# Moving a second shared chunk into the close, and splitting weights on another engine

## The chip, the cores and the metric

One core of one Trainium2 chip runs the kernel. The metric is the device time of one execution in microseconds (us). Engines are named as in the profile: PE multiplies matrices (PEld is its weight load), DVE, ACT and POOL are the vector, scalar and general engines, SP starts DMAs.

## The reference

An input of 2048 tokens x 512 goes through an attention layer and a layer norm; the change does not touch those. What follows works on the normed `x`:

```
s   = sigmoid(x @ gate.T)                     # 16 experts
idx = 4 best experts of the 2 best groups by s + bias;  w = s[idx] / sum(s[idx])
y   = sum over the 4 picks:  w * ((silu(x @ w1[e]) * (x @ w3[e])) @ w2[e])
z   = (silu(x @ sw1) * (x @ sw3)) @ sw2       # shared part, width 2 x 352
out = layernorm(x + y + z)
```

## The kernel before

Attention leaves the normed `x` in SBUF as `acc`, 16 tiles of 128 tokens. The rest has three stages, each a block of its own, so that all five engines must finish one stage before any begins the next.

All products are made in three matmuls of split numbers (`three_products`: low times high, high times low, high times high). So each weight is split after its load: a `_high` copy rounds it, a `_low` subtraction keeps the rest. A set of weights (one expert, or one half of the shared part) has 4352 columns and comes in four quarters of 1088, through the one buffer `staged`; a quarter is loaded again only when its low part is out. Split weights lie in a ring of four slots (`ring_hi`, `ring_lo`; `whi`, `wlo` inside the stages).

**Front** (`front`). First the gate phase: for 4 chunks of 512 tokens PE turns `x` (`gate_turn`), ACT copies it, PE forms the logits, DVE copies these (L1335). ACT rounds quarters of the shared weights between (L1217), POOL subtracts (`piece_low`, L1271). Then DVE runs the routing: a long chain of small steps from L1339, each waiting for the one before, until `slots` (L1398). In the middle it needs PE's counts (`counts`, L1170 to L1175), which stand in PE's order behind the fourth block of chunk 0. Beside it the shared part runs for `EARLY` = 3 of the 4 chunks. A chunk has 6 blocks `m` of its hidden width; a block is `up` (two groups of 12 matmuls, into `b_u1` and `b_u3`), a silu on ACT (L1244), the product `hidden`, its rounding (L1257) and subtraction `hidden_low`, and `down` (12 matmuls). POOL does the elementwise work of blocks 0 to 3, DVE that of all others, the first of them in DVE's order behind `slots`. When `slots` is there, POOL scatters `x` into the experts' tiles in DRAM: 64 indirect DMAs (L1288), with a wait for landing after each 8. DVE adds a chunk's result to `acc` (`add_shared`) only after that chunk is scattered. SP loads the first routed tile (L1089) once all is scattered.

**Routed** (`routed`). PE loops over about 75 tiles of 128 slots, expert by expert. POOL alone splits the weights of experts 1 to 15, and then the two shared sets again, as slots of the ring come free. Nothing of the loop is touched.

**Close** (`combine`). PE makes the fourth chunk's shared part (turns L1682, all six `up`s with two banks each in turn, then all `down`s). For each of 16 tiles `n` POOL gathers 4 rows a token out of DRAM (L1741, four buffers `got`), DVE adds them with their weights (picks, L1789), takes the moments (L1794 to L1798), POOL the power (L1749), DVE `less_mean` (L1763), ACT norms (L1721), SP stores. DVE does one block of the late chunk behind the picks of each of tiles 1 to 6; the chunk is added to tiles 12 to 15 ahead of their picks (L1783).

Of the kernel before, what the change touches and what calls it, by code (L numbers as in the profile page):

```python
# [16 lines left out]
P = 128  # L17
# [29 lines left out]
EARLY = NCH - 1  # L47
# [6 lines left out]
def hb_rows(b):  # L54
    return min(P, INTER - b * P)
# [863 lines left out]
def feed_forward(nc, t, bank, acc, ident, xs, ys, zeroed, sb_in, sem_in):  # L919
# [9 lines left out]
    with whole:  # L929
# [16 lines left out]
        routed(nc, t, bank, ident, xs, ys, tile_expert, first_tile, x, x_in, ring_hi, ring_lo, staged, s_piece, sb, sem)  # L946
        combine(nc, t, bank, acc, ident, ys, slots, pick_w, mv, rstd, neghalf, stats, ring_hi, ring_lo, staged, sb, sem)
# [25 lines left out]
def front(nc, t, bank, acc, ident, xs, zeroed, slots, pick_w, tile_expert, first_tile, neghalf, x, x_in,  # L973
# [8 lines left out]
    with st:  # L982
# [86 lines left out]
        with nc.Block() as block:  # L1069
            @block.sync  # L1070
            def _(sp):
# [136 lines left out]
            def _(act):  # L1208
# [16 lines left out]
                for i in range(NCH * KC):  # L1225
                    gate_raw(i)
                    if i >= 7 and i % 2:
                        piece_high(done)
                        done += 1
                for k in range(KC):  # L1230
                    x_high(0, k)
# [3 lines left out]
                while done < 2 * QUARTERS:  # L1235
                    piece_high(done)
                    done += 1
# [29 lines left out]
            def _(pool):  # L1267
                def piece_low(i):
                    s, cols = piece(i)
                    pool.wait_ge(s_whi, i + 1)  # L1270
                    pool.tensor_tensor(wlo[:, s, cols], staged[:, cols], whi[:, s, cols].bitcast(F32),  # L1271
                                       ALU.subtract).then_inc(s_wlo, 1)

                pool.memset(neghalf[:, :], -0.5)
                for i in range(2 * QUARTERS):
                    piece_low(i)
                for m in range(POOL_BLOCKS):
                    hidden(pool, m)
                    hidden_low(pool, m)
                    piece_low(2 * QUARTERS + m)  # L1280
                for i in range(2 * QUARTERS + POOL_BLOCKS, PIECES):
                    piece_low(i)
# [14 lines left out]
            def _(dve):  # L1297
# [27 lines left out]

                dve.wait_ge(w_in, 48)
# [71 lines left out]
                dve.tensor_copy(slots[:, :, :], slot4[:, :, :]).then_inc(s_slots, 1)  # L1398

# [52 lines left out]
def routed(nc, t, bank, ident, xs, ys, tile_expert, first_tile, x, x_in, whi, wlo, staged, s_piece, sb, sem):  # L1452

    st = ExitStack()
    with st:
# [15 lines left out]
        LAST = E + NSH - 1  # L1478
# [15 lines left out]
        with nc.Block() as block:  # L1494
            @block.sync
            def _(sp):
                for f in range(2, LAST + 1):
                    for q in range(QUARTERS):
                        sp.wait_ge(s_w, (f - 1) * QUARTERS + q + 1)
                        sp.dma_start(staged[:, quarter(q)], t["wexp"][f, :, quarter(q)]).then_inc(st_in[q], 16)  # L1500

            @block.gpsimd
            def _(pool):

                pool.memset(spare[:, :], 0.0).then_inc(s_w, QUARTERS)
                for f in range(1, LAST + 1):
# [12 lines left out]
                end = first_of(pool, E)  # L1519
                pool.wait_ge(y_out, end * 16 + 16)  # L1520
                pool.wait_ge(x_in, end * 16 + 16)

# [55 lines left out]

            @block.scalar
# [38 lines left out]

            @block.vector
# [26 lines left out]


def combine(nc, t, bank, acc, ident, ys, slots, pick_w, mv, rstd, neghalf, stats, whi, wlo, staged, sb, sem):


    st = ExitStack()
    with st:
        NG = 4
        LAG = 3
        NB = NSH * HB
        LATE = EARLY * TPC
        got = [area[:, half * PICK * HID:(half + 1) * PICK * HID].rearrange("p (k d) -> p k d", k=PICK)
               for area in (whi[:, 3, :].bitcast(F32), staged) for half in range(2)]
        spare_hi = whi[:, 2, :]
        xhi, xlo = (spare_hi[:, j * KC * CH:(j + 1) * KC * CH].rearrange("p (k c) -> p k c", k=KC) for j in range(2))  # L1660
        hhi, hlo = (wlo[:, j, 0:NB * CH].rearrange("p (b c) -> p b c", b=NB) for j in (2, 3))
        gate = [sb(f"late_gate{i}", [P, CH], F32, st) for i in range(2)]
        hid = [sb("late_hid", [P, CH], F32, st)] * 2
        s_got = [sem(f"got{i}", st) for i in range(NG)]
        s_sum, s_st, s_mv, s_eps, s_pow, s_done, s_store = (sem(x, st) for x in (
            "ln2_sum", "ln2_stats", "ln2_mv", "ln2_eps", "ln2_pow", "ln2_done", "ln2_store"))
        s_xt, s_xhi, s_xlo, s_up, s_silu, s_hid, s_hhi, s_hlo, s_y, s_late = (sem(x, st) for x in (
            "late_xt", "late_xhi", "late_xlo", "late_up", "late_silu", "late_hid", "late_hhi", "late_hlo", "late_y",
            "late_added"))
        s_bias = sem("ln2_bias", st)  # L1670
        b_y = (bank[6], bank[7], bank[0], bank[1])

        def slot(s):
            return (E + s) % RING

        with nc.Block() as block:
            @block.tensor
            def _(pe):
                for k in range(KC):
                    wait_for(pe, s_xlo, k - 1)  # L1680
                    for i in range(TPC):
                        mm = pe.transpose(bank[k % 2][:, i * P:(i + 1) * P], acc[:, LATE + i, k * P:(k + 1) * P],  # L1682
                                          ident[:, :])
                    mm.then_inc(s_xt, 1)
                pe.wait_ge(s_xlo, KC)
                for q in range(NB):
                    s, b = divmod(q, HB)
                    rows = hb_rows(b)
                    wait_for(pe, s_hid, q - 1)
                    for w in range(2):  # L1690
                        for k in range(KC):
                            at = w13_cols(w, k)[0] + b * P
                            mm = three_products(pe, bank[2 + 2 * w + q % 2][0:rows, :],
                                                (whi[:, slot(s), at:at + rows], wlo[:, slot(s), at:at + rows]),
                                                (xhi[:, k, :], xlo[:, k, :]), k == 0, k == KC - 1)
                    mm.then_inc(s_up, 1)
                pe.wait_ge(s_hlo, NB)
                for i in range(TPC):
                    cols = slice(i * P, (i + 1) * P)
                    for q in range(NB):  # L1700
                        s, b = divmod(q, HB)
                        rows = hb_rows(b)
                        lo_, hi_ = w2_cols(b)
                        mm = three_products(pe, b_y[i][:, :], (hhi[0:rows, q, cols], hlo[0:rows, q, cols]),
                                            (whi[0:rows, slot(s), lo_:hi_], wlo[0:rows, slot(s), lo_:hi_]),
                                            q == 0, q == NB - 1)
                    mm.then_inc(s_y, 1)

            @block.scalar
            def _(act):  # L1710
                for k in range(KC):
                    act.wait_ge(s_xt, k + 1)
                    act.copy(xhi[:, k, :], bank[k % 2][:, :]).then_inc(s_xhi, 1)
                def silu(q):
                    rows = hb_rows(q % HB)
                    act.wait_ge(s_up, q + 1)
                    act.activation(gate[q % 2][0:rows, :], bank[2 + q % 2][0:rows, :], ACT.Silu).then_inc(s_silu, 1)

                def normed(n):
                    act.wait_ge(s_bias, n + 1)  # L1720
                    act.activation(acc[:, n, :], acc[:, n, :], ACT.Identity, bias=mv[:, n, 1:2],  # L1721
                                   scale=rstd[:, n:n + 1]).then_inc(s_done, 1)

                silu(0)
                for q in range(NB):
                    rows = hb_rows(q % HB)
                    act.wait_ge(s_hid, q + 1)
                    act.copy(hhi[0:rows, q, :], hid[q % 2][0:rows, :]).then_inc(s_hhi, 1)
                    if q + 1 < NB:
                        silu(q + 1)  # L1730
                    normed(q)
                for n in range(NB, NT):
                    normed(n)
# [128 lines left out]
```

## Time and profile before

| | us |
|---|---|
| median of 3 runs (lowest, highest) | 2264.8 (2263.96, 2266.87) |
| profiled execution, span | 2263.1 |
| PE busy over the span | 2140.0 (95%) |
| DVE, ACT, POOL busy | 1452.2, 1188.6, 1399.8 |
| mean granted clock of PE | 0.975 |
| stretch of the front | about 1424 to 1623 |
| stretch of the routed loop | about 1623 to 2147 |
| stretch of the close | about 2147 to 2263.1 |

The span runs from the first to the last instruction of one profiled execution. No other time of that execution is given; the median of the runs lies 1.7 us above its span. All starts are in us from the beginning of the span.

### The profile page before, as it was taken

How to read it: one execution, taken by the hardware profiler on the slowest of the kernel's cores; microseconds unless marked ns; L12 is line 12 of the kernel's file. 1: busy time of each engine (PE TensorE's matmuls, PEld its weight loads, DVE VectorE, ACT ScalarE, POOL GpSimd, SP SyncE). 2: the span in 40 equal slices, each digit the busy share in tenths (PEclk: the TensorE clock that was granted, in tenths of full speed). 3: DMA queues.
4: the chain of work that ended last, by engine and by line, in shares of the span. 5: the costliest groups of instructions: out<-in, count | busy, mean ns of one | idle time of the engine just before them, and what ended most of it. 6: DMA issues, size and time to landing. Idle time of an engine off the chain costs nothing. (4 is left out here: it accounts for less than half of the span.)

```text
span 2263.1 us, 43209 instructions
## 1 busy us (share of the span) xinstructions
PE 2140.0 (95%) x13185; PEld 1954.5 (86%) x13186; DVE 1452.2 (64%) x4574; ACT 1188.6 (53%) x3946; POOL 1399.8 (62%) x1963
## 2 busy tenths in 40 slices
PE   6899999999999999999999999899999999989972
PEld 3799999999999999999999998477799999988852
DVE  5688888888888888888888888464222222222276
ACT  2567767667767666766766767521133333322221
POOL 2787667767767767766766766466542202687576
PEclk8999999999999999999999999999999999999986
DMA  5600530000000000000000000434353323566366
GB/s 151 210 22 20 173 131 21 4 22 23 3 21 22 15 9 22 15 8 22 16 8 22 2 1 1 122 110 159 126 164 116 112 84 122 174 195 201 117 192 181
DMA packets 88026, 177.50 MB, mean 78 GB/s; under 512 B 11616, under 2 KB 40992, under 8 KB 87712
## 3 DMA queue, kind: packets, MB, share of 16 engines
q1 hardware_dynamic: 54224, 100.92, 14.7%
q10 hardware_dynamic: 23328, 40.73, 5.4%
q0 software_dynamic: 10288, 33.58, 4.7%
q8 instruction: 92, 1.51, 0.3%
q14 instruction: 94, 0.77, 0.1%
HBM read 108.06 MB, written 67.13 MB: 77 GB/s over the span
## 5 line engine op out<-in xcount | busy, mean ns | idle before, releaser
L957 PE MATMUL bank<-whi,xT_lo 128*128 128x384 f32 x1024 | 366.8, 358 | 4.3 <-PEq L180 3.2
L959 PE MATMUL bank<-whi,xT_hi 128*128 128x384 f32 x1024 | 345.1, 337 | 0.0
L958 PE MATMUL bank<-wlo,xT_hi 128*128 128x384 f32 x1024 | 345.1, 337 | 0.0
L810 POOL TENSOR_TENSOR cross<-nat,rope_tables 128x128 f32<-128x128 f32 x256 | 111.5, 436 | 364.2 <-DVE nat L659 364.2
L736 ACT COPY probT<-bank 128x128 f32<-128x128 f32 (+3 forms) x256 | 109.1, 426 | 302.8 <-PE bank L571 302.7
L1629 DVE TENSOR_TENSOR shlo<-bank,shhi 128x256 fp32r<-128x256 f32 x76 | 32.3, 425 | 287.4 <-ACT shhi L1595 287.4
L957 PE MATMUL bank<-ring_hi,xslo 128*128 128x352 f32 x600 | 202.3, 337 | 10.5 <-issue 9.1
L672 DVE SCALAR_TENSOR_TENSOR prob<-taken,prob 128x32 f32<-128x32 f32 (+15 forms) x256 | 206.1, 805 | 0.9 <-ACT prob L747 0.8
L957 PEld LDWEIGHTS bank<-whi,xT_lo 128*128 128x128 f32 x1024 | 193.4, 189 | 4.9 <-issue 3.5
L959 PE MATMUL bank<-ring_hi,xshi 128*128 128x352 f32 x600 | 194.6, 324 | 0.0
L958 PE MATMUL bank<-ring_lo,xshi 128*128 128x352 f32 x600 | 194.1, 323 | 0.0
L958 PEld LDWEIGHTS bank<-wlo,xT_hi 128*128 128x128 f32 x1024 | 194.0, 189 | 0.0
L959 PEld LDWEIGHTS bank<-whi,xT_hi 128*128 128x128 f32 x1024 | 193.1, 189 | 0.0
L659 DVE TENSOR_TENSOR nat<-bank,bqk 128x256 f32<-128x256 f32 x256 | 108.8, 425 | 131.1 <-PE bank L959 128.8
L745 ACT ACTIVATE prob<-prob,nbias,rstd 128x256 f32<-128x256 f32 (+1 forms) x256 | 152.0, 594 | 77.6 <-DVE nbias L652 72.1
L601 PE MATMUL bank<-probT,cv 128*128 128x128 f32 x1280 | 185.9, 276 | 4.0 <-ACT probT L738 4.0
L819 POOL TENSOR_TENSOR rstd<-ssq,half 128x2 f32<-128x2 f32 x256 | 187.6, 733 | 0.0
L622 DVE TENSOR_TENSOR acc<-acc,bank 128x512 f32<-128x512 f32 x256 | 172.2, 673 | 18.0 <-PE bank L959 17.5
L811 POOL TENSOR_TENSOR roped<-nat,rope_tables 128x256 f32<-128x256 f32 x256 | 183.4, 717 | 0.0
L1516 POOL TENSOR_TENSOR ring_lo<-staged,ring_hi 128x1088 fp32r<-128x1088 f32 x68 | 172.0, 2529 | 5.5
L601 PEld LDWEIGHTS bank<-probT,cv 128*128 128x128 f32 x1280 | 163.6, 192 | 4.7 <-ACT probT L738 4.7
L769 ACT ACTIVATE junk<-nat 128x129 bf16<-128x129 f32 x512 | 158.1, 320 | 0.1
(270 smaller groups left out, 6414.7 us busy)
## 6 DMA issues: line engine op xcount, KB each, us to landing
staged<-in_wexp SPq DMA_DIRECT2D x80, 544.0 KB, 4.0
slots_in<-zeros SPq DMA_DIRECT2D x41, 512.0 KB, 6.3
xslot<-slots_in ACTq DMA_DIRECT2D x76, 256.0 KB, 2.7
slots_out<-yslot ACTq DMA_DIRECT2D x76, 256.0 KB, 2.1
wraw<-in_wh SPq DMA_DIRECT2D x16, 768.0 KB, 4.2
slots_out<-zeros SPq DMA_DIRECT2D x9, 512.0 KB, 6.5
acc<-in_x SPq DMA_DIRECT2D x4, 1024.0 KB, 12.1
wo<-in_Wo SPq DMA_DIRECT2D x16, 256.0 KB, 2.6
```

Of the source, the lines that this page charges most:

```text
L601: mm = pe.matmul(b_ctx[:, 0:P], val, pt, start=(m == 0), stop=(m == len(parts) - 1))
L622: dve.tensor_tensor(acc[:, a.tile, :], acc[:, a.tile, :], b_out[:, :], ALU.add).then_inc(s_acc, 1)
L672: dve.scalar_tensor_tensor(ps, taken[:, 0:w], TAKEN / 2, ps, ALU.is_ge, ALU.mult, accum_out=total[:, a.slot, 0:1]).then_inc(s_total, 1)
L745: act.activation(pl, pl, ACT.Exp, bias=nbias[:, a.slot, 1:2], scale=scale, accum_out=total[:, a.slot, 1:2])
L769: act.activation(junk[:, g, 0:P + 1], nat[:, a.two, g, 0:P + 1], ACT.Square, scale=factor, accum_out=ssq[:, a.slot, g:g + 1]).then_inc(s_s ...
L810: pool.tensor_tensor(cross[:, :, :], nat[:, a.two, :, 0:2 * ROT], sin, ALU.mult).then_inc(s_mult, 1)
L811: pool.tensor_tensor(roped[:, a.two, :, :], nat[:, a.two, :, 0:P], cos, ALU.mult).then_inc(s_mult, 1)
L819: pool.tensor_tensor(rstd[:, a.slot, :], ssq[:, a.slot, :], half[:, :], ALU.pow).then_inc(s_rstd, 1)
L957: pe.matmul(out, wl_, xh_, start=first, stop=False)
L958: pe.matmul(out, wh_, xl_, start=False, stop=False)
L959: return pe.matmul(out, wh_, xh_, start=False, stop=last)
L1516: pool.tensor_tensor(wlo[:, f % RING, quarter(q)], staged[:, quarter(q)], whi[:, f % RING, quarter(q)].bitcast(F32), ALU.subtract).then_in ...
```

## The change

Five edits. `EARLY` goes from 3 to 2, so the front makes chunks 0 and 1 of the shared part and the close makes chunks 2 and 3. `piece_low` moves from POOL to DVE: two quarters behind each of the first three logit copies, two behind the turned `x`, the last four behind `slots`. ACT rounds quarters from the fourth turned `x` on; SP loads the small tables ahead of the first four quarters. `routed` and `combine` become one block. The close has six gather buffers, and its two chunks are laid out as the front's are: one bank for each `up`, `down` one block behind.

```diff
-EARLY = NCH - 1
+EARLY = NCH - 2
 # front, SP
                 sp.dma_start(gateT[:, :, :], ...)
-                for i in range(QUARTERS):
-                    load_piece(i)
                 (ebias, tri, ramp)
+                for i in range(QUARTERS):
+                    load_piece(i)
 # front, ACT
                     gate_raw(i)
-                    if i >= 7 and i % 2:
+                    if i >= 3 and i % 2:
                         piece_high(done)
 (what is left of the first 8 comes before x_high(0, k), not behind the sigmoid)
 # front, POOL: every piece_low(i) is removed
 # front, DVE
                     dve.tensor_copy(logitT[:, :], bank[2 + c % 2][0:E, :]).then_inc(s_lgc, 1)
+                    if c + 1 < NCH:
+                        piece_low(2 * c)
+                        piece_low(2 * c + 1)
                 for k in range(KC):
                     x_low(0, k)
+                piece_low(2 * QUARTERS - 2)
+                piece_low(2 * QUARTERS - 1)
...
                 dve.tensor_copy(slots[:, :, :], slot4[:, :, :]).then_inc(s_slots, 1)
+                for i in range(2 * QUARTERS, PIECES):
+                    piece_low(i)
 # routed_and_close, PE behind down(end)
+                for k in range(KC):
+                    late_turn(0, k)
+                for c in range(LCH):
+                    late_up(c, 0)
+                    for q in range(1, NB):
+                        late_up(c, q)
+                        more = q == NB - 1 and c + 1 < LCH
+                        if more:
+                            late_turn(c + 1, 0)
+                            late_turn(c + 1, 1)
+                        late_down(c, q - 1)
+                        if more:
+                            late_turn(c + 1, 2)
+                            late_turn(c + 1, 3)
+                    late_down(c, NB - 1)
 # late_up: group w=0 waits for silu(m-1), group w=1 waits for hid(m-1) on DVE
 # POOL: y_out, x_in and s_w waited for, then gather(n) and power(n-3) as before, NG = 6
 # ACT: normed(n) five tiles behind; DVE:
+                for n in range(NT):
+                    for m in block_after(n):      # m = 0,1,2 | 3,4,5 | 6,7,8 | 9,10,11 at n = 0,1,2 | 4,5,6 | 8,9,10 | 12,13,14
+                        late_block(m)
+                    picks(n)
+                    if n < NT - TPC:
+                        moments(n)
+                        if n >= LAG:
+                            less_mean(n - LAG)
+                left = NT - TPC - LAG
+                for n in range(NT - TPC, NT):
+                    dve.wait_ge(s_sum, PICK * (n + 1))
+                    late_add(n - LATE)
+                    moments(n)
+                    less_mean(left)
+                    left += 1
+                for n in range(left, NT):
+                    less_mean(n)
```

`late_block(m)` waits for silu and `b_u3`, makes the product, waits for ACT's rounding, subtracts; in block 5 it also makes the low parts of the next chunk's turned `x`, behind block 6 it adds chunk 2's result to tiles 8 to 11. (The comment on `m` is not in the code; the list is `block_after` written out.)

## Rows read from the trace of the kernel before

**Rows 1.** The windows view by stage: window, length, busy and instructions by engine, PEclk, DMA, GB/s

```profile
1424.00:1623.00 199.00, 189.17 (x840) 137.24 (x840) 90.26 (x155) 55.59 (x85) 106.05 (x86) 0.97 0.38 132
...
2147.00:2263.00 116.00, 59.58 (x234) 45.06 (x232) 78.15 (x148) 22.89 (x33) 78.64 (x80) 0.75 0.63 184
```

**Rows 2.** The windows view, two stretches of 5 us after a change of stage

```profile
1625.00:1630.00 5.00, 4.75 (x21) 4.67 (x22) 0.47 (x2) 1.00 (x3) 4.92 (x3) 0.66 0.53 162
...
2150.00:2155.00 5.00, 3.30 (x15) 2.79 (x16) 1.38 (x2) 1.38 (x3) 2.47 (x3) 0.50 0.23 65
```

**Rows 3.** The timeline of PE in the front: start, length, what, idle before

```profile
1492.29 0.55 PE L1175 MATMUL bank<-pickedb,trib 128*128 128x16 bf16 x16
...
1504.30 0.48 PE L957 MATMUL bank<-ring_hi,ring_lo 128*96 128x512 f32 x1 [0.26 <-DVE raw L1060]
...
1530.08 0.47 PE L957 MATMUL bank<-ring_hi,ring_lo 128*128 128x512 f32 x1 [4.33 <-DVE acc L1428]
...
1623.22 0.63 PE L1530 MATMUL bank<-ident,xslot 128*128 128x128 f32 x4 [1.05 <-PEq L1069]
```

**Rows 4.** The timeline of ACT in the front, three silus of shared blocks

```profile
1562.43 0.59 ACT L1244 ACTIVATE raw<-bank 96x512 f32<-96x512 f32 x1 [4.12 <-PE bank L959]
...
1575.24 0.60 ACT L1244 ACTIVATE raw<-bank 128x512 f32<-128x512 f32 x1 [4.95 <-PE bank L959]
...
1614.01 0.59 ACT L1244 ACTIVATE raw<-bank 96x512 f32<-96x512 f32 x1 [4.12 <-PE bank L959]
```

**Rows 5.** The timeline of DVE in the front

```profile
1455.57 2.48 DVE L1323 TENSOR_TENSOR ring_hi<-bank,ring_hi 128x512 fp32r<-128x512 f32 x4 [0.52 <-ACT ring_hi L1222]
...
1459.84 2.51 DVE L1347 TENSOR_TENSOR work<-gbest 128x48 f32<-128x48 f32 x1
...
1474.49 0.21 DVE L1352 TENSOR_TENSOR grank<-grank,work 128x48 f32<-128x48 f32 x1
...
1496.62 0.42 DVE L1383 TENSOR_TENSOR pickedb<-bank,texp 128x256 bf16<-128x256 f32 x1
...
1503.45 0.20 DVE L1398 CAST slots<-slot 128x64 uint32<-128x64 f32 x1
```

**Rows 6.** The timeline of POOL in the front

```profile
1459.77 7.53 POOL L1271 TENSOR_TENSOR ring_lo<-staged,ring_hi 128x1088 fp32r<-128x1088 f32 x3 [4.38 <-ACT ring_hi L1217]
...
1504.57 1.14 POOL L1288 DMA_INDIRECT slots_in<-acc,slots  x1 [9.19 <-DVE slots L1398]
```

**Rows 7.** The timeline of SP, the first routed tile's load

```profile
1606.35 0.33 SPq L1089 DMA_DIRECT2D xslot<-slots_in  x1
```

**Rows 8.** The timeline of PE around the start of the close

```profile
2144.13 0.50 PE L957 MATMUL bank<-ring_hi,shlo 128*128 x1 [2.47 <-DVE shlo L1632]
...
2156.83 0.50 PE L957 MATMUL bank<-ring_hi,ring_lo 128*128 128x512 f32 x1 [1.40 <-DVE ring_hi L1778]
```

**Rows 9.** The timeline of DVE in the close

```profile
2168.89 0.68 DVE L1770 TENSOR_TENSOR late_hid<-late_gate,bank 128x512 f32<-128x512 f32 x1
...
2170.86 0.68 DVE L1794 BATCH_NORM_STATS2 stats<-acc 128x6 f32<-128x512 f32 x1
...
2250.86 0.69 DVE L1794 BATCH_NORM_STATS2 stats<-acc 128x6 f32<-128x512 f32 x1
...
2251.95 0.68 DVE L1783 TENSOR_TENSOR acc<-acc,bank 128x512 f32<-128x512 f32 x1
...
2252.66 3.12 DVE L1789 SCALAR_TENSOR_TENSOR acc<-staged,pick_w,acc 128x512 f32<-128x512 f32 x4
...
2255.82 0.69 DVE L1794 BATCH_NORM_STATS2 stats<-acc 128x6 f32<-128x512 f32 x1
```

**Rows 10.** The timeline of POOL in the close, first and last of 64 gathers

```profile
2151.92 1.09 POOL L1741 DMA_INDIRECT ring_hi<-slots_out,slots  x1 [27.80 <-POOLq L1494]
...
2245.28 1.01 POOL L1741 DMA_INDIRECT staged<-slots_out,slots  x1 [0.30 <-issue]
```

**Rows 11.** The timeline of ACT at the end

```profile
2257.02 1.57 ACT L1721 ACTIVATE acc<-acc,mv,rstd 128x512 f32<-128x512 f32 x2 [4.14 <-DVE mv L1763]
```

More of the change, by code:

```diff
@@ L945, in feed_forward @@
               ring_hi, ring_lo, staged, s_piece, sb, sem)
[L946 to L947 removed]
+        routed_and_close(nc, t, bank, acc, ident, xs, ys, tile_expert, first_tile, x, x_in, slots, pick_w, mv, rstd, neghalf,
+                         stats, ring_hi, ring_lo, staged, s_piece, sb, sem)
 def quarter(q):
@@ L1226, in _ @@
                     gate_raw(i)
-                    if i >= 7 and i % 2:
+                    if i >= 3 and i % 2:
                         piece_high(done)
                         done += 1
+                while done < 2 * QUARTERS:
+                    piece_high(done)
+                    done += 1
                 for k in range(KC):
@@ L1324, in x_low, with piece_low @@
                                       ALU.subtract).then_inc(s_xlo, 1)
+                def piece_low(i):
+                    s, cols = piece(i)
+                    dve.wait_ge(s_whi, i + 1)
+                    dve.tensor_tensor(wlo[:, s, cols], staged[:, cols], whi[:, s, cols].bitcast(F32),
+                                      ALU.subtract).then_inc(s_wlo, 1)
                 dve.wait_ge(w_in, 48)
@@ L1449, in _, with routed_and_close @@
                 add_shared(EARLY - 1)
-def routed(nc, t, bank, ident, xs, ys, tile_expert, first_tile, x, x_in, whi, wlo, staged, s_piece, sb, sem):
+def routed_and_close(nc, t, bank, acc, ident, xs, ys, tile_expert, first_tile, x, x_in, slots, pick_w, mv, rstd, neghalf,
+                     stats, whi, wlo, staged, s_piece, sb, sem):
+    NB = NSH * HB
+    LATE = EARLY * TPC
+    LCH = NCH - EARLY
+    NG = 6
+    LAG = 3
     st = ExitStack()
@@ L1496, in _ @@
             def _(sp):
-                for f in range(2, LAST + 1):
+                for f in range(2, SHARED + 1):
                     for q in range(QUARTERS):
@@ L1505, in _ @@
                 pool.memset(spare[:, :], 0.0).then_inc(s_w, QUARTERS)
-                for f in range(1, LAST + 1):
+                for f in range(1, SHARED + 1):
                     if f >= RING:
@@ L1519, in _, with gather, power @@
                 end = first_of(pool, E)
+                pool.wait_ge(s_w, (SHARED + 1) * QUARTERS)
                 pool.wait_ge(y_out, end * 16 + 16)
                 pool.wait_ge(x_in, end * 16 + 16)
+                pool.tensor_tensor(spare[:, 0:1], spare[:, 1:2], spare[:, 1:2], ALU.add)
+                def gather(n):
+                    if n >= NG:
+                        pool.wait_ge(s_sum, PICK * (n - NG + 1))
+                    for k in range(PICK):
+                        pool.indirect_dma_start(got[n % NG][:, k, :], None, ys[:, :],
+                                                bass.IndirectOffsetOnAxis(ap=slots[:, n, k:k + 1], axis=0),
+                                                bounds_check=MAXT * P - 1, oob_is_err=False).then_inc(s_got[n % NG], 16)
+                    if n:
+                        pool.wait_ge(s_got[(n - 1) % NG], 16 * PICK * ((n - 1) // NG + 1))
+                def power(n):
+                    pool.wait_ge(s_eps, n + 1)
+                    pool.tensor_tensor(rstd[:, n:n + 1], rstd[:, n:n + 1], neghalf[:, :], ALU.pow).then_inc(s_pow, 1)
+                for n in range(NT):
+                    gather(n)
+                    if n >= LAG:
+                        power(n - LAG)
+                for n in range(NT - LAG, NT):
+                    power(n)
             @block.tensor
@@ L1577, in _, with late_turn, late_up @@
                 down(end)
+                def late_turn(c, k):
+                    i = c * KC + k
+                    if i == 0:
+                        pe.wait_ge(s_xlo, end)
+                    wait_for(pe, c_xlo, i - 1)
+                    for j in range(TPC):
+                        mm = pe.transpose(bank[i % 2][:, j * P:(j + 1) * P], acc[:, LATE + c * TPC + j, k * P:(k + 1) * P],
+                                          ident[:, :])
+                    mm.then_inc(c_xt, 1)
+                def late_up(c, q):
+                    m = c * NB + q
+                    s, b = divmod(q, HB)
+                    rows = hb_rows(b)
+                    if q == 0:
+                        pe.wait_ge(c_xlo, (c + 1) * KC)
+                    if c == 0 and b == 0:
+                        pe.wait_ge(s_w, (E + s + 1) * QUARTERS)
+                    wait_for(pe, c_silu, m)
+                    for w, dst, done in ((0, b_u1, c_u1), (1, b_u3, c_u3)):
+                        if w:
+                            wait_for(pe, c_hid, m)
+                        for k in range(KC):
+                            at = w13_cols(w, k)[0] + b * P
+                            mm = three_products(pe, dst[0:rows, :],
+                                                (whi[:, slot(s), at:at + rows], wlo[:, slot(s), at:at + rows]),
+                                                (cxhi[:, k, :], cxlo[:, k, :]), k == 0, k == KC - 1)
+                        mm.then_inc(done, 1)
@@ new lines, in late_down @@
+                def late_down(c, q):
+                    m = c * NB + q
+                    s, b = divmod(q, HB)
+                    rows = hb_rows(b)
+                    lo_, hi_ = w2_cols(b)
+                    pe.wait_ge(c_hlo, m + 1)
+                    if m == 0:
+                        pe.wait_ge(s_y, end)
+                    for i in range(TPC):
+                        if q == 0:
+                            wait_for(pe, c_added, (c - 1) * TPC + i + 1)
+                        cols = slice(i * P, (i + 1) * P)
+                        mm = three_products(pe, b_y[i][:, :], (chhi[0:rows, m % 2, cols], chlo[0:rows, m % 2, cols]),
+                                            (whi[0:rows, slot(s), lo_:hi_], wlo[0:rows, slot(s), lo_:hi_]),
+                                            q == 0, q == NB - 1)
+                        if q == NB - 1:
+                            mm.then_inc(c_y, 1)
+                    if q < NB - 1:
+                        mm.then_inc(c_dn, 1)
@@ new lines, in _ @@
+                for k in range(KC):
+                    late_turn(0, k)
[12 more added lines that the diff above has]
+                    late_down(c, NB - 1)
@@ L1617, in _, with late_x_high, normed @@
                 y_store(end)
+                def late_x_high(c, k):
+                    i = c * KC + k
+                    act.wait_ge(c_xt, i + 1)
+                    wait_for(act, c_u3, c * NB)
+                    act.copy(cxhi[:, k, :], bank[i % 2][:, :]).then_inc(c_xhi, 1)
+                def normed(n):
+                    act.wait_ge(s_bias, n + 1)
+                    act.activation(acc[:, n, :], acc[:, n, :], ACT.Identity, bias=mv[:, n, 1:2],
+                                   scale=rstd[:, n:n + 1]).then_inc(s_done, 1)
+                for k in range(KC):
+                    late_x_high(0, k)
+                left = 0
+                for n in range(NT):
+                    for m in block_after(n):
+                        c, q = divmod(m, NB)
+                        rows = rows_of(m)
+                        more = q == NB - 1 and c + 1 < LCH
+                        wait_for(act, c_hid, m - 1)
+                        act.wait_ge(c_u1, m + 1)
+                        act.activation(cgate[m % 2][0:rows, :], b_u1[0:rows, :], ACT.Silu).then_inc(c_silu, 1)
+                        if more:
+                            late_x_high(c + 1, 0)
+                            late_x_high(c + 1, 1)
+                        act.wait_ge(c_hid, m + 1)
+                        if q == 1:
+                            wait_for(act, c_y, c * TPC)
+                        else:
+                            wait_for(act, c_dn, c * (NB - 1) + max(q - 1, 0))
+                        act.copy(chhi[0:rows, m % 2, :], chid[0:rows, :]).then_inc(c_hhi, 1)
+                        if more:
+                            late_x_high(c + 1, 2)
+                            late_x_high(c + 1, 3)
+                    while left <= n - LAG - 2:
+                        normed(left)
+                        left += 1
+                while left < NT:
+                    normed(left)
+                    left += 1
             @block.vector
@@ new lines, in late_x_low, with late_block @@
+                def late_x_low(c, k):
+                    i = c * KC + k
+                    dve.wait_ge(c_xhi, i + 1)
+                    dve.tensor_tensor(cxlo[:, k, :], bank[i % 2][:, :], cxhi[:, k, :].bitcast(F32),
+                                      ALU.subtract).then_inc(c_xlo, 1)
+                def late_block(m):
+                    c, q = divmod(m, NB)
+                    rows = rows_of(m)
+                    more = q == NB - 1 and c + 1 < LCH
+                    dve.wait_ge(c_silu, m + 1)
+                    dve.wait_ge(c_u3, m + 1)
+                    wait_for(dve, c_hlo, m)
+                    dve.tensor_tensor(chid[0:rows, :], cgate[m % 2][0:rows, :], b_u3[0:rows, :],
+                                      ALU.mult).then_inc(c_hid, 1)
+                    if more:
+                        late_x_low(c + 1, 0)
+                        late_x_low(c + 1, 1)
+                    dve.wait_ge(c_hhi, m + 1)
+                    dve.tensor_tensor(chlo[0:rows, m % 2, :], chid[0:rows, :], chhi[0:rows, m % 2, :].bitcast(F32),
+                                      ALU.subtract).then_inc(c_hlo, 1)
+                    if more:
+                        late_x_low(c + 1, 2)
+                        late_x_low(c + 1, 3)
+                    if c and q == 0:
+                        for i in range(TPC):
+                            late_add((c - 1) * TPC + i)
@@ L1785, in _, with late_add, picks @@
+                def late_add(i):
+                    dve.wait_ge(c_y, i + 1)
+                    dve.tensor_tensor(acc[:, LATE + i, :], acc[:, LATE + i, :], b_y[i % TPC][:, :],
+                                      ALU.add).then_inc(c_added, 1)
+                def picks(n):
+                    if LATE <= n < NT - TPC:
+                        dve.wait_ge(c_added, n - LATE + 1)
                     dve.wait_ge(s_got[n % NG], 16 * PICK * (n // NG + 1))
```

185 lines of the change are left out of this document (38 added, 147 removed).

## The prediction

> **What bounds the kernel now.** I read the page's slices first: PE is busy nine tenths or more nearly everywhere except in the last five slices. So the question is what PE waits for at the edges of the stages. The windows by stage come next [rows 1]. Of the front's 199 us PE is busy 189.2, of the close's 116 only 59.6. The front is bound by PE, the close by something else. The timeline of POOL in the close shows what: 64 gathers stand from 2151.9 to 2246.3 with no gap but the powers [rows 10], 6.05 us a tile once the powers have begun. DVE then needs until 2257.6, ACT and the last stores until 2263.1. A chunk of shared work on PE is 51.6 us. This follows from the silus of ACT: from the last block of chunk 1 to the first of chunk 2 12.8 us, from there to the last of chunk 2 38.8 us [rows 4]. The idea of the change can be read from this: 51.6 us of PE go from a stage that PE bounds to one in which it has 56 us free. What matters is what takes PE's place on both sides.
>
> **The front: the scatter takes PE's place.** Without chunk 2, PE would be ready for the routed loop at about 1567 (first silu of chunk 2 at 1575.2, less 2.8 for its first group, less 1.9 for the turns that fall away, less the 3.5 gained below). But the loop needs all of the scatter. From POOL's first scatter at 1504.57 [rows 6] to SP's load of the first tile at 1606.35 [rows 7] are 101.8 us, and nothing in them waits for PE. So only the start of the scatter counts.
>
> That start hangs on `slots`. In the chain up to it DVE was held up by POOL: a step on 48 columns took 2.51 us while POOL did three quarters in 7.53 us [rows 5, 6], and the same kind of step took 0.21 later [rows 5]. I go through the chain step by step and put the undisturbed length of its like for each long one. This gives some 24 us too much in 45, of which POOL's eight remaining block operations (about 1.3 each) can bring back at most 10. DVE pays for this: two subtractions of 1088 columns stand ahead of the chain. DVE's four of 512 columns took 2.48 [rows 5], so 1.3 each; as bounds I take 1.1 (ACT's copy of the same piece, L1217) and 2.5 (POOL's, a third of 7.53). The chain starts 2 us later (at most 4) and could end 12 to 22 us earlier.
>
> It doesn't, because of PE's counts. They stand behind block 3 and ended at 1492.84 [rows 3]; without two short waits of 0.3 on POOL and DVE they end at 1492.3. DVE came to them only at 1496.62 and had `slots` at 1503.65 [rows 5], 7.03 us later. Now DVE waits for the counts instead: `slots` at 1492.3 + 7.0 = 1499.3, the first scatter 0.9 behind it as before, at 1500.2. That is 4.3 us earlier, whatever becomes of the rest of the chain. The first tile is loaded at 1602.0, landed 2.7 later (the page's figure for that load), and PE begins the loop at 1604.7 instead of 1623.22 [rows 3]: **18.5 us** gained of the 51.6.
>
> What else is edited in the front, at no cost. The first six `piece_low` stand between logit copies that come 4 to 6 us apart, two of them need 2.6; the quarters loaded behind the tables are wanted by ACT only at 1432.5, and the first should be there at 1432 (issue about 1428.4, landing 3.7). ACT's two extra roundings lie in its waits of 1 us for PE; if that cover fails PE loses 1 us in the gate phase, and so does the scatter. The last four `piece_low` stand behind `slots`, 5.2 us (4.4 to 10). Block 4's product on DVE is queued behind them, and PE's next group behind that product: PE began it at 1504.30 [rows 3], now at 1505 (to 1510). PE waited 4.33 us at 1530.08 for chunk 0's addition, which waits for the scatter [rows 3]; with the scatter 4.3 earlier this wait is gone. Either way PE is done 30 us before 1604.7.
>
> PE idles for 37 us there. The clock in the 5 us around the loop's start was already at 0.66 of full [rows 2], that is, part of them at 1.2 GHz; I add 0.5 us (0 to 2) for a start from rest. Sum of the front: **-18.0 us**.
>
> Here a rule of the Trainium skill speaks against the change. SBUF — State Buffer, "Who interferes with whom", says that DVE and POOL share a pair of ports that one holds for a whole instruction, and that POOL's descriptors for an indirect DMA can wait on it. The row of 2.51 us agrees with the first half. If it also held for `piece_low` against the scatter, the four behind `slots` would push it by their whole 5.2 us, and the front would gain 13. By the same section a `tensor_tensor` takes only the read side, which the descriptors (a write) don't need, and the gain stays 18. The first scatter, beside DVE's two operations of block 4, took 1.14 where most took 0.97 [rows 6].
>
> **The routed loop** is moved as a whole. POOL begins its weights with the block, as before, and then waits for slots that PE frees.
>
> **The close: PE takes POOL's place.** I count in the old clock, as if the loop had not moved; its last `down` begins at 2144.13 [rows 8]. Without a new block PE can turn at 2147.6 instead of 2151.2. But ACT comes from storing the last tile (about 2149.0), and then four copies and subtractions follow one by one; the first group began at 2156.83 [rows 8] and now begins at 2153.6. The clock was at 0.50 there [rows 2], so I add 0.8: 2154.4, and block 0's second group is out at 2160.0 (two groups of 2.8).
>
> PE then needs 51.6 + 38.8 = 90.4 us to block 11's second group, if nobody holds it: 2250.4. DVE is the one that could. In each tile with a block it does the block, 1.97 us (2168.89 to 2170.86), picks, 3.16 (2252.66 to 2255.82), and moments, 1.09 (2250.86 to 2251.95) [rows 9]: 6.2 us against PE's 8.35 for a block (36 matmuls). In every fourth tile it has no block, 4.25. Laid out one after the other, DVE reaches its product 2 us late at block 3, 2 late at 6, 5 late at 7, 2.5 late at 8, 5 late at 9, 1 late at 10. PE has 5.6 us of other work each time (`down` of the block before and the next first group), only 2.8 at block 6. So the lags are covered; for what is left I add 0.8: 2251.2. DVE's whole load from 2160 to the last picks is 12 x 1.97 + 16 x 3.16 + 12 x 1.09 + 5 for the turned `x` and the additions of chunk 2, 92 us, and would end at 2252: it is not the bound, but near. POOL is: its gathers end at about 2246 and land before 2250, ahead of DVE's need at 2256. Six buffers instead of four let it run ahead, and that is all they give.
>
> Then comes a tail longer than before. Block 11: 2253.2. Picks of tiles 14 and 15 behind it: 2259.5. Addition (0.71) and moments (1.09) of tiles 12, 13 and 14: 2264.9. Addition of tile 15: its moments begin at 2265.6, where they began at 2255.82 [rows 9]. From there 7.3 us to the end as before, 2272.9. ACT norms tiles 12 to 15 in one go, since `less_mean(12)` comes only behind tile 15's moments; two took 1.57 [rows 11], so the last ends 4.2 behind the moments' start and not 2.8: +1.4. Four stores of 256 KB in 3 us instead of two: +0.7 (0 to 2). The end is at 2275.0 in the old clock: **+11.9 us**.
>
> **Sum.** 2263.1 - 18.0 + 11.9 = 2257.0 for the span; the median of the runs was 1.7 above the span, so **2258.7**.
>
> **Rivals.** (a) The scatter starts no earlier, or runs slower: descriptors held up by DVE, or a gate phase made longer by the new order of loads. For it: DVE gets 12 pieces of work in just this stretch. Against: POOL's scatters vary little. It costs the 4.3 us and up to 2 more: 2263 to 2265. (b) Slower: the close moves in lockstep. Before, each `up` had a bank of its own in turn; now the next second group must wait for DVE's product, and DVE is strictly in order. If PE's cover is not there (the lags reach it whole), the lags add up to 2 + 2 + 5 + 2.5 + 5 + 1 = 17.5 us and the time is 2276; it is slower than before as soon as PE's waits in the close pass 6 us, measurably from 10. Against it: in the front the same layout ran at 8.35 a block without a wait. (c) More is gained: the longer scatters shrink (64 took 1.01 on average, most 0.97: 2.6 us), the late turns lose nothing to the clock, DVE's tail overlaps better: 6 us together, 2252. (d) PE and not the scatter ends the new front, or the scatter is done by 1570: the full 51.6 would count, 2225. The scatter's 101.8 us speak against it.
>
> **How the numbers follow.** A change of 0.2% (4.5 us) is about what a measurement of this kernel can tell. Forecast 0.50, between 2254 and 2262; (a) 0.20; (b) 0.15; (c) 0.12; (d) 0.03. Faster by over 0.2% is below 2260.3: most of the forecast (0.42), (c), (d) and a little of (a), 0.59. Within 0.2%: the rest of the forecast and most of (a), 0.22. Slower: (b) and the end of (a), 0.19. The range reaches from the low end of (c) into (b): 2248 to 2271.
>
> **What would show it.** In the profile of the changed kernel: DVE's L1347 to L1352 at 0.2 us each; DVE idle ahead of L1383 for PE's counts; the first scatter 4 us earlier; PE idle for some 35 us ahead of the first routed turn, released by the scatter or the tile's load; the loop 524 us long as before. In the close: PE all but full for 100 us, DVE waiting for PE at most blocks, POOL waiting for sums or moments. The forecast is wrong if `slots` doesn't wait for the counts, if the scatter takes other than 100 us, or if PE's waits in the close sum to more than 5 us.

## The result, and the profile after

The changed kernel takes 2259.83 us (median of 17 runs, 2256.1 to 2261.32) against 2263.96 for the kernel before (17 runs beside them): a ratio of 0.9982, 95% interval 0.9976 to 0.9989, so 4 us faster. The span of its profile is 2259.2.

The windows by stage, to be read against [rows 1] (window, length, busy and instructions by engine, PEclk, DMA, GB/s):

```profile
1424.00:1607.00 183.00, 136.16 (x608) 95.49 (x608) 70.62 (x146) 44.98 (x67) 75.48 (x73) 0.86 0.40 144
2130.00:2260.00 130.00, 110.67 (x473) 86.86 (x473) 90.22 (x168) 30.93 (x49) 81.60 (x81) 0.91 0.56 164
```

The front is 16 us shorter, and PE is idle in 47 of its 183 us. The close is longer, and PE is busy in 111 of 130 us. The bounds have changed places as forecast. These are the lengths from mark to mark, from the timelines of both kernels. The last column is the change that was forecast:

| from mark to mark, us | before | changed | change forecast |
|---|---|---|---|
| start to the gate phase's first turn | 1425.5 | 1424.1 | 0 |
| to POOL's first scatter | 79.1 | 74.9 | -4.3 |
| to SP's load of the first tile | 101.8 | 102.6 | 0 |
| to PE's first turn of the loop | 16.9 | 5.8 | -14.2 |
| to PE's last routed `down` | 520.9 | 522.7 | +0.5 |
| to the end | 119.0 | 129.2 | +11.9 |

DVE in the front of the changed kernel (timeline: start, length, what, idle before and what ended it), to be read against [rows 5]:

```profile
1457.13 2.48 DVE L1318 TENSOR_TENSOR ring_lo<-staged,ring_hi 128x1088 fp32r<-128x1088 f32 x2
1460.63 0.21 DVE L1347 TENSOR_TENSOR work<-gbest 128x48 f32<-128x48 f32 x1
...
1476.25 0.43 DVE L1379 TENSOR_TENSOR runs<-runs 128x256 f32<-128x256 f32 x1
1491.06 0.42 DVE L1383 TENSOR_TENSOR pickedb<-bank,texp 128x256 bf16<-128x256 f32 x1 [14.39 <-PE bank L1175]
...
1497.89 0.20 DVE L1398 CAST slots<-slot 128x64 uint32<-128x64 f32 x1
1498.00 4.89 DVE L1318 TENSOR_TENSOR ring_lo<-staged,ring_hi 128x1088 fp32r<-128x1088 f32 x4
```

The steps that took 2.51 us beside POOL take 0.21. The chain is through with L1379 at 1476.7, 20 us earlier than L1383 began before (12 to 22 were forecast), and then DVE waits 14.39 us for PE's counts (L1175). Those counts, not the chain, set `slots`, as the prediction says. POOL then scatters, and this is the end of the front, to be read against [rows 3, 6, 7]:

```profile
1499.01 1.29 POOL L1277 DMA_INDIRECT slots_in<-acc,slots  x1 [8.04 <-DVE slots L1398]
1500.60 1.95 POOL L1277 DMA_INDIRECT slots_in<-acc,slots  x1 [0.30 <-issue]
...
1513.85 0.97 POOL L1277 DMA_INDIRECT slots_in<-acc,slots  x1 [3.45 <-DMA slots_in<-acc,slots]
...
1598.75 0.97 POOL L1277 DMA_INDIRECT slots_in<-acc,slots  x1 [0.30 <-issue]
```

```profile
1601.57 0.33 SPq L1089 DMA_DIRECT2D xslot<-slots_in  x1
1607.35 1.09 PE L1583 MATMUL bank<-ident,xslot 128*128 128x128 f32 x4 [42.02 <-PEq L1069]
```

PE has been idle for 42.0 us. The scatter has landed when SP starts the load at 1601.6. The load itself needs 2.7 (the figure of the prediction), but the block begins only at 1607.3. The close, to be read against [rows 8, 9, 11]:

```profile
2130.03 0.49 PE L957 MATMUL bank<-ring_hi,shlo 128*128 x1 [2.47 <-DVE shlo L1791]
2138.63 0.80 PE L957 MATMUL bank<-ring_hi,ring_lo 128*128 128x512 f32 x1 [1.40 <-DVE ring_hi L1809]
```

```profile
2147.38 0.69 DVE L1820 TENSOR_TENSOR late_hid<-late_gate,bank 128x512 f32<-128x512 f32 x1 [8.80 <-PE bank L959]
...
2237.84 0.68 DVE L1820 TENSOR_TENSOR late_hid<-late_gate,bank 96x512 f32<-96x512 f32 x1 [2.10 <-PE bank L959]
2239.21 0.69 DVE L1826 TENSOR_TENSOR ring_lo<-late_hid,ring_lo 96x512 fp32r<-96x512 f32 x1 [0.69 <-ACT ring_lo L1767]
2239.82 6.13 DVE L1847 SCALAR_TENSOR_TENSOR acc<-staged,pick_w,acc 128x512 f32<-128x512 f32 x8
2245.86 0.68 DVE L1837 TENSOR_TENSOR acc<-acc,bank 128x512 f32<-128x512 f32 x1
...
2251.97 0.69 DVE L1855 BATCH_NORM_STATS2 stats<-acc 128x6 f32<-128x512 f32 x1
```

From block 0's product (2147.4) to block 11's (2237.8) are 90.5 us. The windows view shows PE busy in all of the 100 us from 2140 to 2240.

### The profile page after: what moved, and what is told of

Its sections match the earlier page's. It is cut to its first block and busy times, and to the rows that moved or that the text cites. A ratio compares the mean times of both kernels' runs of the same rounds, so it can differ in the third digit from the quotient of the medians.

```text
span 2259.2 us, 43212 instructions
## 1 busy us (share of the span) xinstructions
PE 2135.0 (95%) x13185; PEld 1952.6 (86%) x13186; DVE 1444.7 (64%) x4586; ACT 1187.5 (53%) x3946; POOL 1372.4 (61%) x1952
```

## The experiments

Twelve kernels ran, each beside the kernel before. Ratios are to that kernel, with their 95% interval; what is said against the changed kernel compares medians. Marks are counted from the gate phase's first turn, since attention ahead of it varied between 1423.0 and 1426.6 from profile to profile.

**1. The split alone.** The front as changed, with `EARLY = NCH - 1`; the rest as before.

> The kernel before with the front's edits alone (DVE subtracts the pieces, new order of loads and roundings), three chunks early, routed loop and close as before. My theory: the front stays bound by PE, so the earlier scatter is worth only PE's own waits. In the trace of before these are 4.3 us for chunk 0's addition and 0.5 for POOL and DVE; in the changed kernel 1.4 of the first is left and a wait of 1.4 at block 4 is new. So 2 to 4 us faster than before. Rival (the split costs DVE as much as it frees): within 1 us of before, or slower.

Measured: 2261.6 us, ratio 0.9989 (0.9980 to 0.9998), 2 us faster, at the low end of the forecast. Its interval overlaps that of the changed kernel. The first scatter stands at 74.7 instead of 79.1, the loop begins at 195.8 instead of 197.7. With three chunks early PE still ends the front, so little comes of the earlier scatter.

**2. The old front, two chunks early.** The front of before with the changed `EARLY` and the changed rest.

> The changed kernel with the front of before (POOL subtracts the pieces), but only two chunks early; routed loop and close as changed. My theory: the scatter starts 4.2 us later and everything behind it moves along, so 4.2 us slower than the changed kernel, as slow as before or up to 1 us slower. Rival (the start of the scatter is not what sets the front's end): as fast as the changed kernel, 4 us faster than before.

Measured: 2263.6 us, 0.9998 (0.9989 to 1.0007). First scatter at 79.7, loop at 186.5 instead of 183.3. So without the split nothing is left of the gain, though chunk, single block and new close are all in: the chunk's move is worth it only with the earlier scatter.

**3. Three chunks early in the changed kernel.**

```diff
-EARLY = NCH - 2
+EARLY = NCH - 1
```

> The changed kernel with three chunks early and one late, all else as changed. My theory: front as in the kernel with the split alone, 2 to 4 us gained; the close starts 4 us earlier on PE but is bound by the gathers again, and its new tail (additions of four tiles behind the last picks, four norms in a row) costs 6 us or so against before's. Together 0 to 4 us slower than before, so the move of the chunk is worth 4 to 8 us of the change. Rival (the single block and the split carry the gain, not the chunk): as fast as the changed kernel or faster, 4 us or more below before.

Measured: 2266.2 us, 1.0007 (0.9998 to 1.0016), 6 us slower than the changed kernel. The loop begins at 196.0, 12.8 later; the close is 125.0 us against 129.2. That is 6 us more than the close of before (119.0), and all of it stands behind the last picks: these end 111.7 us behind the last `down` in both kernels, and the end is 13.3 us further on here and 7.3 in the kernel before. What stands there is the new tail, the additions and moments of four tiles in a row. POOL's 64 gathers took longer too, from first start to last 97.5 us instead of 93.4; why is not shown.

**4. Routed loop and close in two blocks**, else as changed.

> The changed kernel with the routed loop and the close in two blocks again, all else as changed. My theory: PE begins to turn at the new block's entry and not 0.1 us behind its last product; by the two traces it starts its first group 12.7 us behind the start of its last routed product instead of 8.6, and PE bounds the close, so 3 to 4.5 us slower than the changed kernel, about as slow as before. Rival (ACT's and DVE's chain sets the start, or the clock takes it back): under 1.5 us.

Measured: 2263.3 us, 0.9996 (0.9987 to 1.0005), about 3 us slower than the changed kernel, though the two intervals overlap a little. The trace shows what decides it, PE's first late group:

```profile
2129.05 0.49 PE L957 MATMUL bank<-ring_hi,shlo 128*128 x1 [2.47 <-DVE shlo L1660]
2136.08 1.94 PE L1712 MATMUL bank<-ident,acc 128*128 128x128 f32 x8 [3.53 <-PEq L1520]
2141.79 0.50 PE L957 MATMUL bank<-ring_hi,ring_lo 128*128 128x512 f32 x1 [1.40 <-DVE ring_hi L1817]
2147.72 0.69 DVE L1828 TENSOR_TENSOR late_hid<-late_gate,bank 128x512 f32<-128x512 f32 x1 [5.99 <-PE bank L959]
```

From the last `down` to that group are 12.7 us here and 8.6 in the changed kernel. But in the changed kernel the group ran at half clock (1.2 GHz, 0.63 us a matmul at 2139.2 to 2143.9), here at full. Block 0's product stands 18.7 us behind the last `down` against 17.3: of 4.1 us the clock took back 2.8 in this profile. It does not always. In the profiles of experiments 5 and 8 the merged close had its first group at full clock, and its whole length was 126.8 and 125.7 us instead of 129.2, with the same instructions. Of the eleven profiles with a merged close four had the first group at half clock for most of its length or all of it (the changed kernel and experiments 2, 9 and 12). This may be a part of the scatter between runs.

**5. The counts earlier.**

```diff
-                        if c == 0 and q == 3:
+                        if c == 0 and q == 1:
                             counts()
```

> The changed kernel with PE's counts behind block 1 of chunk 0 instead of block 3. In the trace of the changed kernel DVE waits 14.4 us for the counts, and PE could make them about 16.5 us earlier (two blocks). My theory: slots and the scatter come 14 us earlier (DVE is ready at 1476.7, the counts then at about 1474), the scatter still sets the end of the front (PE is done 42 us ahead of the loop), so the whole kernel is 13 to 15 us faster than the changed one, about 2246. Rival (the scatter ends at a time of its own, or PE's idle time in front of the loop hides something else): less than 5 us.

Measured: 2252.4 us, 0.9956 (0.9942 to 0.9969). That is 7.4 us by the medians and not 14. `slots` did come 13.6 us earlier (60.4 us behind the mark instead of 74.0), but the first scatter only 6.3 (68.6 instead of 74.9), since POOL had its share of block 3 in front of it, which waits for PE:

```profile
1490.43 1.35 POOL L1057 TENSOR_TENSOR raw<-raw 128x512 f32<-128x512 f32 x1 [4.66 <-ACT raw L1247]
1492.57 1.29 POOL L1066 TENSOR_TENSOR ring_lo<-raw,ring_lo 128x512 fp32r<-128x512 f32 x1 [0.80 <-ACT ring_lo L1257]
1494.03 1.14 POOL L1277 DMA_INDIRECT slots_in<-acc,slots  x1 [0.17 <-issue]
```

**6. The scatter's pause moved.** With two semaphores in turn for even and odd tiles:

```diff
-                    if n % 2:
-                        pool.wait_ge(s_scat[n // TPC], 16 * PICK * (n % TPC + 1))
+                    if n:
+                        m = n - 1
+                        pool.wait_ge(s_scat[m // TPC][m % 2], 16 * PICK * (m % TPC // 2 + 1))
```

> The changed kernel with the scatter's pause moved: POOL waits after each tile for the landing of the tile before (two semaphores in turn), and no longer after each two tiles for both. My theory: the seven pauses of 2.5 to 3.5 us go, 64 scatters at 1.28 us take 82 us instead of 100, the loop starts 17 us earlier, the kernel is 15 to 18 us faster than the changed one, about 2243. Rival (the DMA rings are the limit and the pauses only show it): the scatters get longer by what the pauses gave, under 3 us gained.

Measured: 2244.8 us, 0.9914 (0.9900 to 0.9928), 15 us below the changed kernel. The 64 scatters span 84.3 us instead of 99.7, the loop begins at 167.7 instead of 183.3. The scatter is 15.5 us shorter and the loop begins 15.6 earlier, so the scatter is what ends the front.

**7. Both.**

> Counts behind block 1 and the moved pause together. My theory: the scatter ends near 144 us after the gate phase's start, PE ends its two chunks at 141, so the two are almost even; with 5.8 us of change of block the loop starts near 150 instead of 183. 31 to 34 us faster than the changed kernel, about 2227. Rival (PE becomes the bound first, or waits for the earlier additions): up to 5 us less.

Measured: 2235.5 us, 0.9877 (0.9862 to 0.9892); loop at 159.7. The two gains add up (7.4 and 15.0 alone, 24.3 together); of some 8 us that are missing to the forecast, 7 are those that experiment 5 had shown.

**8 and 9. What the change of block costs.** First the load alone moved into the next block, then SP's waits for the scatter taken away too.

> The changed kernel with SP's load of the first routed tile at the head of the next block instead of the end of the front. It tells what the 5.8 us between that load and the loop's start are, of which the load itself is 2.7. If the change of block waits for the load that is under way, the block changes at about 178.5 us after the gate phase's start and PE starts at 181 to 182. If the change of block takes its time behind POOL's last indirect DMA, the block changes at 183 as before and PE starts at 185 to 186, 2.7 us later than in the changed kernel.

> The changed kernel with SP's load of the first routed tile at the head of the next block and SP's waits for the scatter gone, so that in the last 36 us of the front POOL alone has anything to do. If the 5.8 us of the change of block are POOL's, the next block begins at 183 us after the gate phase's start again. If they are SP's (its queue with a wait or a load late in it), it begins at 178.

Measured: the block began at 183.3 and 183.4, after 183.2 in the changed kernel, each time 7.60 us behind the end of POOL's last scatter, and PE 2.6 to 2.7 later, behind the load. So it is neither the load nor SP. POOL in experiment 9:

```profile
1601.38 0.97 POOL L1274 DMA_INDIRECT slots_in<-acc,slots  x1 [0.30 <-issue]
1609.96 0.10 POOL L1533 MEMSET spare<- 128x2 f32 x1 [7.60 <-POOLq L1069]
```

All other engines had been idle for over 41 us. (One run each: 2259.4 and 2266.2 us.)

**10. POOL with three blocks.** Experiment 7 with `POOL_BLOCKS = 3`.

> The kernel with both edits of the scatter, and POOL doing the elementwise work of blocks 0 to 2 only, DVE that of block 3 too. In the kernel with early counts slots was there at 1485.8, but the first scatter stood at 1494.0 in POOL's queue behind its work for block 3, which waits for PE. My theory: that queue is the next gate; the scatter starts 7 us earlier, at 61 us after the gate phase's start instead of 68.6, the loop at 152 to 153 instead of 159.7, and the kernel is 6 to 8 us faster than the one with both edits, about 2228. Rival (DVE's four pieces and block 3 behind slots hold PE up and PE becomes the bound): under 3 us.

Measured: 2233.0 us, 0.9866 (0.9850 to 0.9883). The first scatter stands at 61.8 instead of 68.6, as forecast, the loop at 155.1 and not 152.5. The medians show less, 2.5 us, with four runs each that spread over 3 to 6 us: by the time alone this is not told from nothing, nor from the rival's "under 3". The rival's cause is not there, since PE was done 16.7 us before the next block began. In the profile 2.2 us of the gain are missing because the 64 scatters took 84.7 us instead of 82.5, all of it in the first eight, which again run beside DVE's four pieces.

**11. The waits in the next block**, on top of 10: POOL ends the front at its last issue, SP waits and loads in the next block.

> The kernel pool3 with the waits for the scatter's landing, and the load of the first tile, moved from the end of the front to SP's start of the next block; POOL ends the front with the issue of its last scatter. Theory A (the 5.8 us of the change of block are POOL's and run from its last issue, so that the landing and they overlap): block entry 2.5 us earlier, the load's 2.7 us behind it, so the loop starts at the same time or 1 us earlier. Theory B (they run from the landing whatever stands in the program): entry as in pool3, the loop 2.7 us later.

Measured: 2232.6 us, 0.9863 (0.9846 to 0.9879), the same as 10. POOL's idle time to the next block fell from 7.58 to 5.55 us, and the loop began at 155.4. Theory A holds: the time runs from POOL's last issue when POOL waits for nothing behind it. With the wait the next block began 5.8 us behind the landing. What the landing gave, the load took.

**12. Four gather buffers** in the changed kernel (`NG = 4`).

> The changed kernel with four gather buffers instead of six. My theory: no difference (within 1 us), since before each gather POOL waits for the moments of three tiles back anyway, and PE bounds the close. Rival (POOL's lead of more than three tiles covers something): 2 us or more slower than the changed kernel.

Measured: 2260.3 us, 0.9981 (0.9971 to 0.9990). No difference that these runs can tell, so the six buffers give nothing measurable here.

The versions of 5, 6, 7, 10 and 11 beat both kernels; 10 and 11, alike, are 31 us faster than before.

## Why the prediction was right, point by point

- **The scatter takes PE's place in the front.** Right, by experiments 5 to 7: each microsecond off the scatter's end is off the loop's start. Its start was forecast 4.3 us earlier by the counts and came 4.2 earlier. PE's wait for chunk 0's addition was said to be gone and was 1.4 us, and a wait of 1.4 at block 4 was new; PE was done long before, so they cost nothing.
- **The scatter's length.** Forecast unchanged; up to SP's load it grew by 0.8. Its first eight took 14.8 us to the ninth's start instead of 13.0, beside DVE's four pieces. In experiment 5, where DVE had ended the pieces before the first scatter, they took 12.6, in experiment 2, where POOL makes the pieces, 12.9, in experiment 1 with the pieces 15.5. The second scatter took 1.94 or 1.95 us in all ten profiles in which the pieces overlap it, and 0.98 or 0.99 in the other four. So the rule of the Trainium skill weighed in the prediction (SBUF — State Buffer, "Who interferes with whom") showed in a small part: by the prediction's full hold it would have been about 5, by the rule that a `tensor_tensor` leaves the descriptors alone 0. That the pieces are the cause is read from these profiles; no run changed them alone.
- **From the scatter to the loop.** This term was mis-sized: 2.7 us for the load, measured 5.8. The step took the change of block for free, since it was 0.3 us behind DVE's last instruction in the kernel before. There POOL's last scatter had ended 18.7 us before the new block, and the time that passes behind POOL's work was hidden; the cover went with the chunk. This is the largest error in the front, 3.1 us.
- **The clock behind PE's idle time.** 0.5 forecast, the loop's length grew by 1.8, nearly all in the first tile (second turn 9.4 us behind the first instead of 7.9). The granted clock was 0.50 from 1606 to 1615 here, behind 42 us of idle time; in the kernel before it was 0.67 to 0.76 from 1625 to 1631, behind 1.05 us.
- **The close.** 11.9 forecast, 10.2 measured. Block 11's product was forecast at 2251.2 in the old clock and stood at 2251.9, tile 15's moments at 2265.6 and 2266.1. DVE's lags were covered, as said: PE had no gap. But DVE was nearer to the bound than the prediction's sign of it, "DVE waiting for PE at most blocks": it waited so at three of twelve. The start was 1.7 us earlier, and the two groups of block 0 took 3.2 us longer than forecast, the first of them at half clock. The error is in the last term, mis-sized by 2.1: from tile 15's moments to the end 9.4 were forecast and 7.3 measured, as before. Not the norms and stores set the end. From ACT's last norm to the end are 4.5 us before and 3.1 after, but from POOL's last power 5.55 and 5.56. So the end goes with POOL, whose last power didn't wait for ACT's four norms; the 1.4 and 0.7 added for those and the stores were to be left out.
- **The sum.** Errors of +3.1, +0.8 and +1.3 stood against -1.7, and 1.4 us of attention that has nothing to do with the change: -3.9 in the profiles where -6.1 was forecast, -4.1 in the medians. That the sum is off by 2 us only, with terms off by 5.2 one way, is luck in part: the mechanism was right, but these sizes were no better known than the whole gain.
- **The rivals.** (a) was not the case: the scatter did start earlier. Experiment 2 shows what it would have cost, all of the gain. What (a) feared, DVE's work beside the scatter, went with a scatter 0.8 to 2.5 us longer than before's in the seven profiles that have the pieces on DVE, the old place of the counts and the old pause. (b) the lockstep did not happen. (c) did not either: the scatters took 1.015 us on average instead of 1.013, and the loop's start lost more to the clock than forecast. (d) was ruled out by the scatter, but experiments 6, 7, 10 and 11 show that most of it was to be had by starting the scatter earlier and shortening it.

## What to carry to other kernels

When work leaves the engine that bounds a stage, ask first what ends last then, and what starts that: here one count in PE's order and a pause in a loop of DMAs were worth 24 us on top of the 4 that the change brought (experiment 7), and with one block less on POOL 27 (experiment 10, the last 2.5 of them not certain). A cost that was measured as nothing may have been hidden (the change of block, 0.3 us or 5.8); look for the engine that was early. And an edit that helps one resource should be tried without its partner: the moved chunk without the split gave nothing.

## What the runs showed of the hardware

- Blocks in which POOL has issued indirect DMAs ended no sooner than 5.5 to 5.8 us behind POOL's last work. The end of the kernel stands so behind its last power in all 14 profiles (5.55 to 5.76). The front's end stood 5.55 us behind the last scatter with nothing waited for (experiment 11), and with the landing waited for 5.8 behind the landing, which is 7.6 behind the scatter. Where POOL had none in the block, the next one began sooner: in experiment 4 0.3 us behind POOL's last instruction. That the indirect DMAs are the reason is read from this difference and was not tested; what POOL does in that time the profile doesn't show.
- The first group after the routed loop ran at 0.5 or at full clock with the same instructions and nearly the same starts. From its start to that of the third group are 8.5 us in the changed kernel and 5.7 in experiment 5, a difference of 2.8 us in the close.
- A stretch of four subtractions on DVE (4.9 us) beside POOL's indirect DMAs went with a second DMA of 1.94 or 1.95 us instead of 0.98 or 0.99, in ten profiles against four.
